# Cross attention, heads of width 64: k of a pair made ahead of q, two waits moved to the product for scores, the context loaded in four pieces

### What is the reference?

```python
def _L1_xattn_ref(x, context, Wq, Wk, Wv, Wo, bo):      # 16 heads of width 64
    q = (x @ Wq).reshape(b, n, H, DH)                   # n = 512 rows per batch
    k = (context @ Wk * SCALE).reshape(b, m, H, DH)     # m = 512
    v = (context @ Wv).reshape(b, m, H, DH)
    scores = jnp.einsum('bihd,bjhd->bhij', q, k)
    attn = jax.nn.softmax(scores, axis=-1)
    out = jnp.einsum('bhij,bjhd->bihd', attn, v)
    out = out.reshape(b, n, H * DH)
    return out @ Wo + bo

x = _layernorm(x + _L1_xattn_ref(x, ctx_1024, ...))
```

### What was edited?

The product for k of a pair moves to the earlier place (five steps ahead of the pair) and to SPARE, the product for q to the later place (three steps ahead) and to ROW_BANK, with the copies of both. Of a new head's waits, the one for the low part of k and the one for GpSimd's copy of q move from the product for maxima to the product for scores, seven steps later. GpSimd's copy for the first head of a pair moves from the fourth step to the sixth, the transfer of k for it from the fifth to the third. The context of the next batch comes in four transfers of 128 KB, at the steps 23, 27, 31 and 35 of a batch, each issued last in its step.

```diff
@@ -2046,7 +2046,7 @@
         v_ones = Signal(kit, "s5_v_ones", ["V"])
-        ctx_in = Signal(kit, "ctx2_in", range(B), step=16)
+        ctx_in = Signal(kit, "ctx2_in", [0] + [(b, k) for b in range(1, B) for k in range(4)], step=16)
         src_high = Signal(kit, "src2_high", [(b, c) for b in range(B) for c in range(DC)])
@@ -2099,6 +2099,11 @@
 
+        def pair_bank(of):
+            return ROW_BANK if of == "q" else SPARE
+
+        CONTEXT = (23, 27, 31, 35)
+
         def pe():
@@ -2154,7 +2159,7 @@
             def pair_product(b, g, of):
-                bk, w, src = (SPARE, "Wq2", srcp) if of == "q" else (ROW_BANK, "Wk2", ctxp)
+                bk, (w, src) = pair_bank(of), ("Wq2", srcp) if of == "q" else ("Wk2", ctxp)
                 n = bk.use((of, b, g), takers=2)
@@ -2193,9 +2198,7 @@
                     if j == 0:
-                        PE.wait_ge(SPARE.free, SPARE.free_at["q", b, h // 2] - 1 + h % 2)
-                        PE.wait_ge(ROW_BANK.free, ROW_BANK.free_at["k", b, h // 2] - 1 + h % 2)
-                        PE.wait_ge(q_again.sem, q_again[b, h])
+                        PE.wait_ge(pair_bank("q").free, pair_bank("q").free_at["q", b, h // 2] - 1 + h % 2)
                         PE.wait_ge(k_again[h % 2].sem, k_again[h % 2][b, h])
@@ -2204,6 +2207,8 @@
                     if kt == 0:
+                        PE.wait_ge(pair_bank("k").free, pair_bank("k").free_at["k", b, h // 2] - 1 + h % 2)
+                        PE.wait_ge(q_again.sem, q_again[b, h])
                         PE.wait_ge(rowed[h % 2].sem, rowed[h % 2][b, h])
@@ -2241,7 +2246,7 @@
                         v_in(b, t, n, bk)
-                for r, of in ((3, "q"), (5, "k")):
+                for r, of in ((3, "k"), (5, "q")):
                     p = of_group(s, r)
@@ -2313,9 +2318,9 @@
                 if b is not None:
-                    A.wait_ge(ctx_in.sem, ctx_in[b])
+                    A.wait_ge(ctx_in.sem, ctx_in[(b, 3) if b else 0])
                     if b:
-                        A.wait_ge(ROW_BANK.full, ROW_BANK.full_at["k", b - 1, GROUPS - 1])
+                        A.wait_ge(pair_bank("k").full, pair_bank("k").full_at["k", b - 1, GROUPS - 1])
                     A.activation(ctxp[0], ctxT, ACT.Copy).then_inc(ctx_high.sem, ctx_high.inc(b))
@@ -2329,11 +2334,11 @@
                         A.activation(V_hi[:, t, n * 8:(n + 1) * 8, 0:HD], bk.ap.rearrange("p (h f) -> p h f", f=HD), ACT.Copy).then_inc(v_high.sem, v_high.inc((b, t, n)))
-                for r, of, half in ((3, "q", 0), (5, "k", 0), (6, "q", 1), (6, "k", 1)):
+                for r, of, half in ((3, "k", 0), (5, "q", 0), (6, "k", 1), (6, "q", 1)):
                     p = of_group(s, r)
                     if p is not None:
                         b, h = p[0], 2 * p[1] + half
-                        z, bk = h % SLOTS, SPARE if of == "q" else ROW_BANK
+                        z, bk = h % SLOTS, pair_bank(of)
                         ps = bk.ap[half * HD:(half + 1) * HD]
@@ -2395,11 +2400,11 @@
                         V.scalar_tensor_tensor(srcp[1][:, c, :], SPARE.ap, HD ** -0.5, plain(srcp[0][:, c, :]), ALU.mult, ALU.subtract).then_inc(SPARE.free, 1)
-                for r, of, half in ((4, "q", 0), (6, "k", 0), (7, "q", 1), (7, "k", 1)):
+                for r, of, half in ((4, "k", 0), (6, "q", 0), (7, "k", 1), (7, "q", 1)):
                     p = of_group(s, r)
                     if p is not None:
                         b, h = p[0], 2 * p[1] + half
-                        z, bk = h % SLOTS, SPARE if of == "q" else ROW_BANK
+                        z, bk = h % SLOTS, pair_bank(of)
                         ps = bk.ap[half * HD:(half + 1) * HD]
@@ -2483,7 +2488,7 @@
                     G.tensor_tensor(STp[u % NHI][1], ST[u % NFULL], plain(STp[u % NHI][0]), ALU.subtract).then_inc(low["pool"].sem, low["pool"].inc(u))
-                for r, half in ((4, 0), (7, 1)):
+                for r, half in ((6, 0), (7, 1)):
                     p = of_group(s, r)
@@ -2521,17 +2526,13 @@
             for s in range(FIRST, LAST):
-                b = of_batch(s, 40 - STEPS)
-                if b:
-                    SP.wait_ge(ctx_low.sem, ctx_low[b - 1])
-                    SP.dma_start(ctxT, T["ctxT"][b]).then_inc(ctx_in.sem, ctx_in.inc(b))
                 u = s - ROW_LAG - 1
                 if 0 <= u < END and u % TB == 0:
                     b, h, _ = place(u)
                     z = h % 2
                     SP.wait_ge(ROW_BANK.free, ROW_BANK.free_at["row", b, h])
                     SP.dma_start(plain(q2[h % SLOTS][MAX_ROW:MAX_ROW + 1, :]).rearrange("p (j q) -> p j q", q=P), plain(rowbuf[z])).then_inc(rowed[z].sem, rowed[z].inc((b, h)))
-                for r, half in ((5, 0), (6, 1)):
+                for r, half in ((3, 0), (6, 1)):
                     p = of_group(s, r)
@@ -2564,6 +2565,12 @@
                     SP.dma_start(rinv[z], bass.AP(rinv_d.tensor, z * S, [[0, HD], [1, S]])).then_inc(rinv_in[z].sem, rinv_in[z].inc((b, h)))
+                for k, r in enumerate(CONTEXT):
+                    b = of_batch(s, r - STEPS)
+                    if b:
+                        c, part = k // 2, slice(k % 2 * S // 2, (k % 2 + 1) * S // 2)
+                        SP.wait_ge(ctx_low.sem, ctx_low[b - 1])
+                        SP.dma_start(ctxT[:, c, part], T["ctxT"][b, :, c, part]).then_inc(ctx_in.sem, ctx_in.inc((b, k)))
         pe()
```

### What did one profiled run look like?

The page is one execution under the profiler, slowest core; times in us unless marked ns, Lnnn a source line. Parts: engine busy times, 40 slices in busy tenths (PEclk is TensorE's granted clock), DMA queues, the critical chain, the costliest instruction groups (busy, mean ns, idle before and its releaser), DMA issues. The chain is left out here.

```text
span 1940.6 us, 23744 instructions
## 1 busy us (share of the span) xinstructions
PE 1664.0 (86%) x7455; PEld 1211.9 (62%) x7455; DVE 1144.8 (59%) x2243; ACT 1013.7 (52%) x1942; POOL 985.8 (51%) x832
## 2 busy tenths in 40 slices
PE   5999985999955898979978989999999998589882
PEld 2677773877843665656656656666666666466651
DVE  5766664666656685868736655665575574632223
ACT  2254433455420685857784766676676675232222
POOL 3100002344233585757773765675575585068885
PEclk9999996999986899999998999999999999689996
DMA  6001004444335223132120110120121121258777
GB/s 216 1 12 33 4 19 160 122 108 119 75 95 141 77 60 83 45 81 62 23 101 14 33 38 23 34 65 25 24 65 29 28 56 29 65 124 198 181 177 174
DMA packets 96929, 146.41 MB, mean 75 GB/s; under 512 B 22727, under 2 KB 61836, under 8 KB 93974
## 3 DMA queue, kind: packets, MB, share of 16 engines
q1 hardware_dynamic: 68176, 106.75, 19.0%
q0 software_dynamic: 18432, 26.36, 7.5%
q10 hardware_dynamic: 10198, 11.80, 2.0%
HBM read 102.09 MB, written 36.41 MB: 71 GB/s over the span
## 5 line engine op out<-in xcount | busy, mean ns | idle before, releaser
L2485 POOL TENSOR_TENSOR STp_lo_use<-ST_use,STp_hi_use 128x512 fp32r<-128x512 f32 x256 | 337.6, 1328 | 200.0 <-ACT ST_use L2298 198.4
L1891 POOL TENSOR_TENSOR STp_lo<-ST,STp_hi 128x512 fp32r<-128x512 f32 x192 | 248.3, 1314 | 106.2 <-ACT ST L1652 104.9
L2376 DVE TENSOR_REDUCE nmax_use<-bank 128x1 f32<-128x512 f32 x256 | 173.5, 679 | 111.2 <-PE bank L2200 106.8
L2294 ACT ACTIVATE STp_hi_use<-bank 128x512 fp32r<-128x512 f32 x256 | 152.9, 597 | 161.9 <-PE bank L2226 157.9
L1778 DVE TENSOR_REDUCE nmax<-bank 128x1 f32<-128x512 f32 x256 | 171.1, 684 | 54.1 <-PE bank L1567 53.4
L1567 PE MATMUL bank<-rows_k,rows_q 65*128 65x512 f32 x256 | 135.7, 539 | 38.7 <-DVE nmax L1778 20.6
L2298 ACT ACTIVATE ST_use<-bank 128x512 f32<-128x512 f32 x256 | 151.8, 593 | 2.1 <-POOL STp_lo_use L2485 2.1
L1649 ACT ACTIVATE STp_hi<-bank 128x512 fp32r<-128x512 f32 x192 | 116.9, 609 | 57.9 <-PE bank L1578 57.6
L2200 PE MATMUL bank<-ks,qs 128*128 128x512 f32 x256 | 111.5, 436 | 9.3 <-DMA ks<-ks 8.6
L1652 ACT ACTIVATE ST<-bank 128x512 f32<-128x512 f32 x192 | 118.3, 616 | 0.0
L2904 POOL DMA_INDIRECT acc_scratch<-res,sidx_all x64 | 102.1, 1595 | 24.6 <-issue 17.1
(11 more groups left out here) (463 smaller groups left out, 4631.0 us busy)
## 6 DMA issues: line engine op xcount, KB each, us to landing
stage<-in_W SPq DMA_DIRECT2D x16, 1024.0 KB, 4.9
Wgu<-in_Wgu SPq DMA_DIRECT2D x32, 384.0 KB, 3.4
rows_q<-hop_scratch SPq DMA_DIRECT2D x32, 256.0 KB, 4.2
ks<-ks SPq DMA_DIRECT2D x64, 128.0 KB, 2.3
rinv<-rinv_scratch SPq DMA_DIRECT2D x64, 128.0 KB, 2.9
rows_k<-hop_scratch SPq DMA_DIRECT2D x24, 256.0 KB, 5.3
hop_scratch<-qkp_hi SPq DMA_DIRECT2D x20, 256.0 KB
X<-acc_scratch SPq DMA_DIRECT2D x8, 512.0 KB, 5.7
```

What stands on the lines that cost most here:

```text
L1891: G.tensor_tensor(parts_of(u)[1], ST[u % TB], plain(parts_of(u)[0]), ALU.subtract).then_inc(low.sem, low.inc(u))
L2294: A.activation(STp[u % NHI][0], bk.ap, ACT.Exp)
L2376: V.tensor_reduce(nmax[:, (h % 2) * TB + j:(h % 2) * TB + j + 1], bk.ap, AX.X, ALU.max, negate=True).then_inc(bk.free, 1)
L2485: G.tensor_tensor(STp[u % NHI][1], ST[u % NFULL], plain(STp[u % NHI][0]), ALU.subtract).then_inc(low["pool"].sem, low["pool"].inc(u))
```

### What were the times without the change?

| | |
|---|---|
| time, median of 3 runs | 1935.96 us (1929.82 to 1938.39) |
| span of the profiled execution | 1940.6 us |
| TensorE busy in the span | 86% |
| VectorE, ScalarE, GpSimd busy | 59%, 52%, 51% |
| TensorE busy, 1180 to 1330 us (inside the stage) | 143.03 of 150 us |
| ScalarE, GpSimd, VectorE busy, same stretch | 100.39, 97.19, 93.87 us |
| granted TensorE clock, same stretch | 0.99 |
| granted TensorE clock, 1121.5 to 1126.0, 1126.0 to 1132.0 us | 0.50, 0.86 |
| granted TensorE clock, 1272 to 1280, 1432 to 1440 us | 0.87, 0.82 |
| loads of the context in the stage: time to landing, median | 4.1 us |

### What did the forecast say?

TensorE was taken to bound the stage, so only its stops could be won: 13 us for the context plus 3 us for restarts, 16 us, less one for smaller waits. Forecast 1921 us, range 1910 to 1930.

### What happened to the run time?

About level: a run takes 0.25% less time than it did.

With 20 runs of each, the changed kernel took 1931.17 us (1925.76 to 1938.39) against 1935.91 us (1929.82 to 1940.74). The ratio is 0.9975, with a 95% interval of 0.9967 to 0.9984: 4.7 us less, where 15 us less was forecast. The two profiled executions, 1940.6 and 1928.4 us, lie 12.2 us apart, so they overstate the difference of the medians; what follows uses them for single stretches only.

What follows compares the result with a forecast made beforehand.

Steps and rivals of the forecast that it cites:

- The context's load: 512 KB queued ahead of the row of maxima; in four earlier pieces it should stop nothing, about 13 us gained.
- three stops in front of the product for scores: TensorE stands 3.39, 2.20 and 2.07 us for the late row of maxima; 7.4 us to win.
- 5.5 us at the lower clock behind them: After each stop for the late row, the granted clock is lower for a while: 3.1, 1.0 and 1.4 us lost.
- The stop at the start of a pair: TensorE waits for k's copy 34 times, 22.5 us; with k earlier it goes, but the transposition waits that much longer.
- Only one restart of about 0.1 us a pair is saved, 3 us in all: At a pair's start, TensorE comes half a microsecond sooner and waits that much longer at the transposition; 3 us gained.
- VectorE's release of the bank: VectorE frees ROW_BANK's second half last; the transposition waits for it, 15.8 us over 30 times, ending at the same time.
- The 15.09 in the forecast's working: Term in ROW_BANK's release time at a pair's start: 15.09 + 0.69 = 1215.78; TensorE went on at 1215.84.
- The chance of a change within 0.5%: Whole kernel: within 0.5% 0.23, faster by over 0.5% 0.74, slower 0.03.

### Why the forecast gain of 15 us came out as 4.7

**The context's load: right, and near the forecast size.** The forecast put 13 us on it: 7.4 us of three stops in front of the product for scores, where a 512 KB load stood in the queue ahead of a row of maxima of 2 KB, and 5.5 us at the lower clock behind them. With the context loaded in four pieces, and nothing else changed, the kernel took 9.9 us less (1928.86 against 1938.78) on one chip and 12.2 us less (1926.25 against 1938.40) on another. In the profiled executions the three stretches of 16 steps around these loads took 35.95, 33.53 and 34.05 us before, and 30.08, 30.13 and 30.56 us with the pieces, 12.8 us less in all. In the kernel before the granted clock stood at 0.50, that is 1.2 GHz, from 1121.5 to 1126.0 us behind the stop of 3.39 us, and for part of the time behind those of 2.20 and 2.07 us (0.58 over 1278 to 1282 us, 0.59 over 1431 to 1434). In the changed kernel it stayed at 1.00, that is 2.4 GHz, from 1110 to 1145, from 1260 to 1300 and from 1410 to 1450 us.

**The stop at the start of a pair: moved, as forecast.** With k ahead of q, the wait for its copy fell from 22.5 to 1.4 us, and the wait at the transposition one step on rose from 15.8 to 30.0 us. With the order of q and k changed alone, the kernel took 1939.71 us against 1938.78, ratio 1.0002 (0.9989 to 1.0015).

**"Only one restart of about 0.1 us a pair is saved, 3 us in all": this step failed.** Nothing was saved: a plain pair (steps 32 to 39 of batch 0) took 14.96 us before and 15.00 us after, and the order of q and k alone left the median as it was. And beside the four pieces, the order of q and k cost 5.0 us: 1931.25 us with it, 1926.25 us without, on the same chip. The forecast had this half of the change as a gain of 3 us, and only 1 us off for smaller waits. This is the main cause of the small outcome: of the 10 to 12 us that the pieces give, the other half of the change takes some 5 back.

**What sets a plain pair.** The forecast blamed VectorE's release of the bank. With the odd half of q taken first, that release came 0.73 us sooner, and the product for scores three steps into the pair began at the same 1116.21 us; steps 16 to 255 took 546.1 us, as against 546.0 and 546.5 in two profiles of the changed kernel. So the release is not the limit. (The 15.09 in the forecast's working stands for 1215.09, the start in its row.) The timelines point to a chain in its place: TensorE's last product of step 6, ScalarE's exponentials with both odd copies between them, its copy of the row of maxima 4.14 us after their start (1114.05 - 1109.91), and the row's transfer, after which TensorE goes on at 1116.21. In both orders the transposition comes 3.21 us after the chain's first exponential, with TensorE's stop for k inside it or without; so that stop, and its restart, gave nothing. That this chain is the limit is read from the timelines and not shown by a run. With ScalarE's two odd copies cut from 0.59 to 0.22 us, a plain pair became longer, 15.64 us: one VectorE product of two operands in SBUF took 2.64 us beside GpSimd in place of 0.685, and TensorE stood 1.31 us for the maxima behind it.

**Where the order of q and k costs.** In the old order, TensorE's stop for k at a pair's start lies right behind the last product for scores, and it partly absorbs a late row: with the four pieces and the old order, after a stop of 0.66 us for the row the stop for k was 0.27 us in place of 0.72. With k early there is nothing to absorb it. The row of maxima that step 47 needs is late in batches 1 to 3, beside two stores of 512 KB, in the kernel before as well; with the new order the waiting product began 3.81 us after the row's issue. So steps 40 to 55 of batches 1 to 3 took 93.20 us with the new order and 90.94 us without. With the stores issued two steps later and all else as changed they took 91.29 us. So in these profiles, one or two of each kernel, the stores account for 1.9 us. From step 16 to step 255 the traces have 546.0 and 546.5 us with the new order and 543.4 twice without, 2.9 us in all; 0.7 of it lies in the last seven steps, and the first seven steps, 0.8 us shorter with the new order, give about as much back. The other 3 of the 5.0 us stay open. The two profiled executions on the chip of this comparison are 5.3 us apart (1932.1 and 1926.8 us), but steps 1 to 255 took 577.7 us in the one and 577.9 in the other, as steps 8 to 15, which swing from 17.9 to 20.5 us between profiles, hid the cost; the rest of the 5.3 us lies outside the stage's steps. And the interval of each ratio reaches about 2.7 us to either side, so that the 5.0 us is itself uncertain by more than that.

**One profile is not the median.** The two profiled executions differ by 12.2 us where the medians differ by 4.7. When the stage before it ended, the changed kernel was already 4.3 us ahead, in code that is the same (1002.05 against 1006.38 us); at step 1 of this stage it was 2.6 us ahead, and from there to step 255 it took 10.1 us less. That is twice the difference of the medians. The profiled execution of the kernel before, 1940.6 us long, lies 4.7 us above that kernel's median, so its stops may be longer than usual. It fits that with the order of q and k alone steps 16 to 255 took 2.5 us less than in it, where the medians have 0.9 us more; but it isn't shown. The sizes of the forecast came from this one execution. A cost of 5 us can't be read from two such spans; it took two kernels on one chip to see it.

**The range.** It ran from 1910 to 1930 us; the median came out 1.2 us above it. The chance of a change within 0.5% stood at 0.23, and that case came.

### What carries over to other kernels?

In this kernel a stop on the busiest engine turned out to be worth its length only where the chain that lets the engine go on a step later didn't start ahead of it. So measure from the last event that both stops share (here ScalarE's first exponential, 3.21 us to the transposition in both kernels) before counting a gain. A wait that looks useless may absorb a late transfer from somewhere else; taking it away exposes that one. Keep large transfers away from small ones on which the busiest engine waits, in the same queue and in the others: here three loads of 512 KB, each put just ahead of a row of 2 KB, cost 10 to 12 us together, and moving them away changed no byte of what is loaded.

### What did the hardware show beyond that?

The length of a stop alone didn't decide whether TensorE's clock fell. Near the start of the stage the changed kernel has the same stop in two profiles:

```profile
1045.07 0.08 PEld L2240 LDWEIGHTS bank<-ident,nmax_use 128*4 128x4 f32 x1 [2.01 <-DVE qs L2411]
```

```profile
1049.13 0.08 PEld L2240 LDWEIGHTS bank<-ident,nmax_use 128*4 128x4 f32 x1 [2.02 <-DVE qs L2411]
```

In the first the granted clock was 0.50 from 1045 to 1050 us, and steps 8 to 15 took 20.14 us; in the second it was 1.00 from 1040 to 1070 us, and they took 17.91. With the order of q and k alone the clock was 0.57 from 1118 to 1122 us behind a stop of 2.58 us, and stayed at 1.00 behind those of 1.74 and 1.93 us. So the 5.5 us that the forecast took for the clock held for the execution it was read from, and may differ in another.

VectorE's product of two SBUF operands of 64x512 took 0.685 us in the median. In the changed kernel it took 1.43 us (start 1113.70) where it began behind the first of GpSimd's instructions (start 1113.29; one takes 1.29 us alone) and got in ahead of the second:

```profile
1113.29 4.25 POOL L2490 TENSOR_TENSOR STp_lo_use<-ST_use,STp_hi_use 128x512 fp32r<-128x512 f32 x3 [0.38 <-ACT ST_use L2303]
...
1113.70 1.43 DVE L2429 TENSOR_TENSOR attT<-raw,rinv 64x512 f32<-64x512 f32 x1
```

With the short copies it took 2.64 us: it waited for both and ended at 1116.87, 0.55 us after GpSimd's end at 1113.78 + 2.54 = 1116.32. The Trainium skill, "SBUF — State Buffer", section "SBUF: two separate sides", says that a VectorE instruction with two SBUF inputs and a GpSimd instruction that reads SBUF share a port pair, that whichever starts first holds it for its whole length, and that the other is blocked. This trace agrees; the loser here waited even for two GpSimd instructions in a row.

The copy of k, 128 KB within SBUF, landed in 2.3 us in the median in the kernel before, and in 2.2 us in the changed one. The Trainium skill, "DMA: Bandwidth & Descriptors", section "Anatomy of one DMA — SWDGE (gpsimd) path", puts a transfer issued by GpSimd at about 2.0 us plus its bytes at 436 GB/s, which for 128 KB would be an estimate of 2.3 us; these copies come from another queue, and come out within 0.1 us of it.
